# Row maxima of context attention: turned by VectorE and carried by transfers instead of a TensorE product, with another order of the weighted values in the last two entries

## What was changed

The maxima are reduced into `top`, now 128 x 32 with 8 columns in use, in the order of halves before groups. VectorE transposes it in blocks of 32 x 32 into `turned`, and one step later SyncE writes `turned` with four transfers into rows 0 and 64 of the stacked queries. The rows of ones in the stacked keys become rows of -1, so that no negation is needed. The eight products of `shift`, ScalarE's two copies and the identity in fp16 go. Scores of an entry wait for the transfers where they waited for ScalarE's copy. VectorE overwrites `turned` only when the transfers that read its former contents have landed. Apart from that, in steps 30 to 32 the weighted values are formed after every chunk, two chunks behind the scores, where they were formed in pairs.

```diff
-    PER_STEP = {"exp": CHUNKS, "V": 3, "K": 3, "shift": 1, "den": 1, "y": 1}
-    PLAN = {0: [("K", 0)], 2: [("K", 1)], 4: [("K", 2), ("shift", 0)], 6: [("V", 0)],
+    PER_STEP = {"exp": CHUNKS, "V": 3, "K": 3, "den": 1, "y": 1}
+    PLAN = {0: [("K", 0)], 2: [("K", 1)], 4: [("K", 2)], 6: [("V", 0)],
...
-        fills = ((self.ones, 1.0), (self.zeros[:], 0.0), (self.one[:], 1.0), (self.own_head[:], 0.0),
+        fills = ((self.ones, -1.0), (self.zeros[:], 0.0), (self.one[:], 1.0), (self.own_head[:], 0.0),
...
-        top = sb("c0_top", [PT, 8], F16)
-        ident_f16 = sb("c0_ident_f16", [128, 128], F16)
+        top = sb("c0_top", [128, 32], F16)
+        turned = sb("c0_turned", [128, 32], F16)
...
+                if has(s, -1, B - 1):
+                    sp.wait_ge(turned_made, s + 2)
+                    wait_pos(sp, e_ready, CHUNKS * s)
+                    rows = Qst[(u + 1) % SLOTS][0:128:64, :, :, :].rearrange("h g j q -> h g (j q)")
+                    for row in range(0, PT, 32):
+                        end = min(row + 32, PT)
+                        sp.dma_start(rows[:, :, row:end], turned[row:row + 8, 0:end - row]).then_inc(shift_made[h], 16)
...
-            def shift(s, u, i, k):
-                h, unit = u % 2, ("shift", k)
-                pe.wait_ge(top_made, s + 2)
-                if s == -1:
-                    pe.wait_ge(ident_made, 1)
-                units.wait_free(pe, s, h, i, unit)
-                for half in range(2):
-                    for g in range(GROUPS):
-                        mm = nc.tensor.matmul(psE[:, units.slot(h, unit), half, PT * g:PT * (g + 1)],
-                                              top[:, 2 * g + half:2 * g + half + 1].to_broadcast([PT, 128]),
-                                              ident_f16[0:PT, 0:PT], start=True, stop=True)
-                mm.then_inc(ready["shift"], 1)
...
-                    units.wait_read(pe, s - 1, i, ("shift", 0))
+                    pe.wait_ge(shift_made[1 - h], 64 * (s // 2 + 1))
...
-                    if c % TAIL == TAIL - 1:
+                    if s >= B - 2:
+                        at = c - TAIL
+                        if at >= 0 and s < B:
+                            weighted_values(s, u, i, at)
+                        if at < 0:
+                            weighted_values(s - 1, (u - 1) % SLOTS, i, at + CHUNKS)
+                    elif c % TAIL == TAIL - 1:
...
-                            tile, third = 2 * (k // 6) + k % 2, k % 6 // 2
+                            tile, third = GROUPS * (k % 2) + k // 6, k % 6 // 2
...
-                    wait_pos(dve, ready["shift"], s + 2)
-                    nc.vector.tensor_reduce(top[:], thirds[:], AX.X, ALU.max).then_inc(top_made, 1)
+                    nc.vector.tensor_reduce(top[0:PT, 0:8], thirds[:], AX.X, ALU.max).then_inc(top_made, 1)
+                    dve.wait_ge(top_made, s + 3)
+                    if has(s, -1, B - 2):
+                        dve.wait_ge(shift_made[h], 32 * (s + 2 + h))
+                    nc.vector.transpose(turned[:], top[:]).then_inc(turned_made, 1)
...
-            def move_shift(s, u, i, k):
-                h, unit = u % 2, ("shift", k)
-                units.wait_ready(act, s, i, unit)
-                for half in range(2):
-                    row = slice(64 * half, 64 * half + 1)
-                    moved = nc.scalar.activation(Qst[(u + 1) % SLOTS][row, :, :, :],
-                                                 psE[row, units.slot(h, unit), half, 0:BLK].rearrange(
-                                                     "p (g j s) -> p g j s", g=GROUPS, j=2), ACT.Copy, scale=-1.0)
-                moved.then_inc(read["shift"], 1)
```

More of the change, by code:

```diff
@@ L576, in has @@
     def has(kind, s):
-        low, high = {"exp": (0, B), "V": (-1, B - 1), "K": (-3, B - 3), "max": (-2, B - 2), "shift": (-1, B - 1),
+        low, high = {"exp": (0, B), "V": (-1, B - 1), "K": (-3, B - 3), "max": (-2, B - 2),
                      "den": (2, B + 1), "y": (2, B + 1)}[kind]
@@ L585, in count @@
     def count(self, kind, k, s, i):
-        turn = {"exp": s, "V": s + 1, "K": s + 3, "shift": s + 1, "den": i - 1, "y": i - 1}[kind]
+        turn = {"exp": s, "V": s + 1, "K": s + 3, "den": i - 1, "y": i - 1}[kind]
         return self.PER_STEP[kind] * turn + k + 1
@@ L786, in context_attention @@
         den_gathered, rden_made, rden_spread = (sem(f"c0_{n}") for n in ("den_gathered", "rden_made", "rden_spread"))
-        top_made, ident_made = sem("c0_top_made"), sem("c0_ident_made")
+        top_made, turned_made = sem("c0_top_made"), sem("c0_turned_made")
+        shift_made = [sem(f"c0_shift_made{v}") for v in range(2)]
         max_ready, max_read, av_done, o_moved = (sem(f"c0_{n}") for n in ("max_ready", "max_read", "av_done", "o_moved"))
@@ L978, in weighted_values @@
                 mm.then_inc(av_done, 1)
-            make = {"V": values, "K": keys, "shift": shift, "den": denominators, "y": output}
+            make = {"V": values, "K": keys, "den": denominators, "y": output}
             def step(s, u, i):
@@ L1005, in _ @@
             core.wait_small(dve, "c0")
+            nc.vector.memset(top[:], 0.0)
             def queries():
@@ L1064, in _ @@
             core.wait_small(act, "c0")
-            nc.scalar.copy(ident_f16[:], core.ident[:]).then_inc(ident_made, 1)
             act.wait_ge(bo_ready, 1)
@@ L1094, in move_keys @@
                                      ACT.Copy, scale=1.0 / W_SCALE).then_inc(read["K"], 1)
-            def move_shift(s, u, i, k):
-                h, unit = u % 2, ("shift", k)
-                units.wait_ready(act, s, i, unit)
-                for half in range(2):
-                    row = slice(64 * half, 64 * half + 1)
-                    moved = nc.scalar.activation(Qst[(u + 1) % SLOTS][row, :, :, :],
-                                                 psE[row, units.slot(h, unit), half, 0:BLK].rearrange(
-                                                     "p (g j s) -> p g j s", g=GROUPS, j=2), ACT.Copy, scale=-1.0)
-                moved.then_inc(read["shift"], 1)
-            move = {"V": move_values, "K": move_keys, "shift": move_shift}
+            move = {"V": move_values, "K": move_keys}
             def step(s, u, i):
```

## The computation

```python
qh = jnp.einsum('bsd,hdk->bhsk', q, W_q)
kh = jnp.einsum('bsd,hdk->bhsk', k, W_k)
vh = jnp.einsum('bsd,hdk->bhsk', v, W_v)
scores = jnp.einsum('bhqk,bhsk->bhqs', qh, kh) * inv_sqrt_dk
attn = jax.nn.softmax(scores, axis=-1)
ctx = jnp.einsum('bhqs,bhsk->bhqk', attn, vh)
```

## The kernel as it stood

| | before |
|---|---|
| time, median of 3 (lowest to highest) | 1462.32 us (1459.37 to 1465.71) |
| time of the profiled execution | 1463.04 us |
| its span in the trace | 1461.2 us |
| mean granted TensorE clock, of full speed | 0.905 |
| busy: TensorE matmul / VectorE / ScalarE / GpSimd | 84% / 67% / 55% / 35% |

### Profiler output for the unedited kernel

One profiled execution on the slowest core, in us unless ns is written; L12 is line 12 of the kernel. 1 busy time (PEld: TensorE's weight loads), 2 busy tenths in 40 slices (PEclk: granted clock), 3 DMA queues, 4 the chain that ended last, 5 costly groups with the idle time before them and its releaser, 6 DMA issues. The chain is left out here.

```text
span 1461.2 us, 44628 instructions
## 1 busy us (share of the span) xinstructions
PE 1234.3 (84%) x17559; PEld 870.8 (60%) x17559; DVE 981.4 (67%) x2332; ACT 800.0 (55%) x1312; POOL 512.5 (35%) x546
## 2 busy tenths in 40 slices
PE   5895999999999999999986599978968967661895
PEld 2672466666666666666665367756754644351795
DVE  3786788888888888888870556656754533237796
ACT  1563387777777777787765522233544654442122
POOL 4724666666666667766600300003310000012000
PEclk9896599999999999999998599989987998875898
DMA  5201333323333333223210200009203999811301
GB/s 145 64 0 58 111 113 113 113 95 108 99 95 113 113 113 108 94 91 103 92 35 2 87 1 1 0 10 265 71 17 93 271 237 257 212 65 80 90 2 26
DMA packets 61592, 137.43 MB, mean 94 GB/s; under 512 B 24816, under 2 KB 34400, under 8 KB 60544
## 3 DMA queue, kind: packets, MB, share of 16 engines
q1 hardware_dynamic: 61440, 135.18, 31.6%
HBM read 92.65 MB, written 0.95 MB: 64 GB/s over the span
## 5 line engine op out<-in xcount | busy, mean ns | idle before, releaser
L1034 DVE TENSOR_REDUCE c_thirds<-c_ring 112x1 f32<-112x500 f32 x768 | 484.8, 674 | 110.9 <-PE c_ring L917 108.0
L1114 ACT ACTIVATE c_P<-c_psE 125x896 f32<-125x896 f32 x384 | 349.7, 919 | 121.4 <-PE c_psE L960 119.4
L960 PE MATMUL c_psE<-c_Qst,c_Kst 64*125 64x112 f16 x3072 | 169.3, 230 | 17.0 <-ACT c_P L1114 9.1
L972 PE MATMUL c_psO<-c_P,c_V 125*32 125x168 f32 x3072 | 169.6, 314 | 0.0
L960 PEld LDWEIGHTS c_psE<-c_Qst,c_Kst 64*125 64x125 f16 x3072 | 119.1, 135 | 75.3 <-ACT c_P L1114 46.5
L917 PE MATMUL c_ring<-c_Kst,c_Qst 64*112 64x500 f16 x768 | 158.8, 392 | 5.7 <-DVE c_thirds L1034 2.8
L870 POOL TENSOR_TENSOR c_k_hi<-c_keys_f,c_one 128x500 f16<-128x500 f32 x93 | 95.0, 1022 | 194.6 <-ACT c_keys_f L1093 154.1
L679 POOL TENSOR_TENSOR c_ctx_lo<-c_ctx_f,c_ctx_hi 128x500 f16<-128x500 f32 x96 | 109.3, 1139 | 7.5
L975 PE MATMUL c_psO<-c_P,c_V 125*32 125x56 f32 x3072 | 108.7, 214 | 0.0
L873 POOL TENSOR_TENSOR c_k_lo<-c_keys_f,c_k_hi 128x500 f16<-128x500 f32 x93 | 105.6, 1136 | 7.3
L975 PEld LDWEIGHTS c_psO<-c_P,c_V 125*32 125x32 f32 x3072 | 100.4, 111 | 10.3
(11 more groups left out here) (327 smaller groups left out, 2490.7 us busy)
## 6 DMA issues: line engine op xcount, KB each, us to landing
c_ctx_f<-in_ctxT SPq DMA_DIRECT2D x32, 750.0 KB, 4.3
c_Kst<-c_k_hi SPq DMA_DIRECT2D x64, 375.0 KB
c_ctxT<-in_ctxT SPq DMA_DIRECT2D x32, 750.0 KB, 24.6
c_rows<-in_ctx SPq DMA_DIRECT2D x32, 672.0 KB
c_Kst<-c_k_lo SPq DMA_DIRECT2D x32, 375.0 KB
m_spread<-m_flat SPq DMA_DIRECT2D x8, 392.0 KB, 7.4
c_mask<-in_mask SPq DMA_DIRECT2D x32, 82.0 KB
c_rows<-in_ctx SPq DMA_DIRECT2D x32, 78.0 KB
```

Of the source, the lines that this page charges most:

```text
L960: mm = nc.tensor.matmul(psE[0:CHUNK, units.slot(h, unit), half, PT * g:PT * (g + 1)], Kst[u][rows, g, CHUNK * c:CHUNK * (c + 1)], Qst[u][r ...
L972: nc.tensor.matmul(psO[R * g:R * g + R, 0:3, 0:S], V3[:, h, c, g, :], P[:, c % P_SLOTS, g, 0:3 * S], start=(c == 0), stop=(c == CHUNKS - 1 ...
L1034: nc.vector.tensor_reduce(thirds[:, tile, third:third + 1], ring[k % Units.RING][0:PT, 0:THIRD], AX.X, ALU.max).then_inc(max_read, 1)
L1114: nc.scalar.activation(P[:, c % P_SLOTS, :, :].rearrange("p g (a n) -> p a g n", a=2), psE[0:CHUNK, units.slot(u % 2, ("exp", c)), :, 0:2 ...
```

## Forecast, written ahead of the run

TensorE was taken to set the pace in the full steps, busy 97.23 of 100 us. The terms 16 - 1 + 6 + 2 = 23 us, taken from 1462 us, gave 1439 us, range 1430 to 1449 us.

## Timing with the edit

The edit saved 1.7% of the run time.

| | before | after |
|---|---|---|
| time, median of 6 (lowest to highest) | 1461.27 us (1455.13 to 1465.71) | 1435.98 us (1432.93 to 1440.85) |
| span of the profiled execution | 1461.2 us | 1431.2 us |
| mean granted TensorE clock | 0.905 | 0.909 |

The ratio of the times is 0.9833, with a 95% interval of 0.9804 to 0.9862: the kernel became 1.7% faster, by 25.3 us between the medians (1461.27 - 1435.98). One execution in this document, of 1460.33 us with the shift part alone, was in a slower state, and its kernel's ratio and median leave it out.

A forecast was written before the change was run, and what follows sets the result against it.

The forecast's parts named there:

- The gain of the full steps: Full steps: removing eight TensorE shift products saves 0.53 us a step; ScalarE's copies lie beside them; about 30 steps, 16 us.
- That 16 us: Full steps: 0.53 us of TensorE time for the eight shift products, over about 30 steps.
- VectorE's price: Full steps: the added small transpose, a third of a microsecond with its wait, costs only about 1 us in all.
- The tail's sum: Last two entries: 6 us from exponentials following each other chunk by chunk, plus 2 us from avoiding half clock.
- 6 us for the order: Last two entries: chunk by chunk saves up to 0.88 us a pair; 12 pairs, some held by other work.
- 2 us for the clock: Tail: a denser tail may avoid about 10 us at half clock; 2 us as a mean of both cases.
- The way to a slower kernel that was named: Each step: small transfers and SyncE's waits delay maxima by 1 us; with VectorE's work, about 1472 us; chance of slower 0.04.

The follow-up runs named there:

- the shift part alone: The changed kernel with the weighted values formed in pairs again in the last two entries; 1447.38 us, ratio to the kernel before 0.9897.

## Afterwards

### Why the prediction was right in its sum, and where its steps were wrong

**The main cause, as measured.** Nearly all of the 25.3 us comes from two places of the context attention, 22.4 us in the profiles. The full steps became shorter, from 19.64 to 19.09 us on average, 15.8 us in all in the profiles, because the making of the shift left TensorE and ScalarE at once. The tail of the last two entries became 6.6 us shorter, from 49.71 to 43.11 us, because the new order let the exponentials follow each other more closely and kept TensorE's clock at full. With the new way of the maxima alone the full step was 19.08 us; with the new order of the tail alone it stayed at 19.64 us and the tail fell to 43.92 us.

**The gain of the full steps had the right size and the wrong owner.** The prediction took 0.53 us a step for eight TensorE products, times 30, and said that ScalarE's two copies lie beside them. That step failed. With eight products of that shape put back alone, the step was 19.33 us: they account for 0.24 us. (The ten times of that kernel, with a median of 1448.86 us, spread over 15.6 us and give no finer answer.) With two copies put back alone, the step was 19.69 us, all of the old length, and the time 1458.21 us against 1458.93 us before: no gain in the full steps would have been left, had only the products gone. That 16 us came near the measured 15.8 us is luck in part: it holds because the copies went too.

The trace of the kernel before shows the copies' hold, around chunks 4 to 6 (start us, length us):

```profile
611.00 0.59 ACT L1093 ACTIVATE c_keys_f<-c_psE 128x500 f32<-128x500 f32 x1
611.70 1.08 ACT L1101 ACTIVATE c_Qst<-c_psE 1x448 f16<-1x448 f32 x2
612.81 1.73 ACT L1114 ACTIVATE c_P<-c_psE 125x896 f32<-125x896 f32 x2
...
613.40 0.38 PE L917 MATMUL c_ring<-c_Kst,c_Qst 64*112 64x500 f16 x2
613.78 0.27 PE L898 MATMUL c_psE<-c_wv_hi,c_ctx_hi 128*125 128x128 f16 x1
```

The exponential of chunk 5 starts behind the copies and ends at 613.73, and the first values, which need its PSUM slot, start at 613.78. In each of the steps 4 to 27 this distance is 0.05 or 0.06 us; in the changed kernel it is 0.61 to 0.67 us, so there they no longer wait for it. TensorE alone would have come to them about 0.07 us earlier, since other values start 0.31 us after their pair of score tiles and these 0.38 us. So two chains of nearly equal length ran side by side, ScalarE's a little longer, and the old kernel paid once for both and not their sum. ScalarE had only 79 of 100 us busy, but around chunk 4 it had two exponentials of 0.92 us, a move of keys of 0.59 us and copies of 1.08 us (3.51 us) for two chunks that take TensorE 2.93 us in the changed kernel (598.79 to 601.72). With the copies alone put back, TensorE idled 0.60 us before the values; in the kernel before the products filled that time.

A third part went with the shift and was put back by no run: its turn in the order of the two PSUM slots. Before, the scores of chunk 5 took the slot of the last keys and started 0.05 us after ScalarE's move of these ended (611.64 after 611.59), again in each of the steps 4 to 27; so the 0.53 us read from 611.11 to 611.64 was bounded by this wait as well as by the products. In the changed kernel they take the slot of chunk 4 and start 0.56 to 0.64 us before that move ends. What this turn alone would cost is not shown.

**Busy shares could not show it.** TensorE was busy for 97.23 of 100 us before and 97.49 after, with a step that is 2.8% shorter. The Trainium skill, Perfetto Trace Analysis, section Identifying the Most-Contended Engine, says that the matmul busy share is no good measure of how close one is to the roofline, that is, to the engine's peak rate; these two rows agree. The same section calls occupancy, for ScalarE, a fair measure of how close one is to it. Here 79% as a mean over steps hid a local limit, and the measurement decides.

**VectorE's price was about twice the 1 us that was taken off.** The transpose lasts 211 ns. In most steps it is hidden: those steps became 0.65 to 0.67 us shorter. Every fourth step (8, 12 and so on to 24) became only 0.34 to 0.37 us shorter. There VectorE's loop of four steps turns, and in the changed kernel it comes to the new step late:

```profile
402.36 0.21 DVE L1063 STREAM_TRANSPOSE c_turned<-c_top 128x32 f16<-128x32 f16 x1
...
402.98 2.43 DVE L1036 TENSOR_REDUCE c_thirds<-c_ring 112x1 f32<-112x500 f32 x4 [0.41 <-issue]
...
403.36 0.77 PE L925 MATMUL c_ring<-c_Kst,c_Qst 64*112 64x500 f16 x2
```

The idle 0.41 us before 402.98 waits for nothing that the profile shows, and TensorE's pair of score tiles takes 0.77 us instead of 0.38. About 0.3 us in each of the six or so turns is some 2 us, an estimate. The kernels with the products or the copies put back, which have the transpose too, lose about 0.3 us in the same steps. That the loop's turn is the reason is read from where it happens; it wasn't tested.

**The tail's sum, 6 us for the order and 2 us for the clock, came near 6.6 us, though a pair of chunks gained less than half of what was allowed for it.** A pair was to fall by up to 0.88 us and fell by 0.38, from 2.72 to 2.34 us; from the first to the last scores of the last entry the new order brought 0.8 us (13.95 to 13.13). The reading that fits: the slot order is still that of the full steps, so where keys or values would stand between two chunks and are absent, both chunks have the same slot, and the scores of one start 0.05 us after the exponential of the other ends. That was read from the code and the timeline, and not tried. Most of the rest, 5.7 us, lies in the entry before the last (22.90 to 17.24 us from its first scores to those of the last), and with it the clock; no run parts the clock's share of this from the order's. Before, the clock was at 1.2 GHz for about 10 us, after a stretch in which TensorE was often idle; with the order alone it stayed at 2.4 GHz. All four profiled kernels with the new order kept the full clock through the scores of the tail, and both with the old order lost it. With the new way of the maxima alone the clock fell too, and the tail took 54.55 us in the profile, more than before the change. There the two parts of the change do not add: the gain in the full steps came with a loss in the tail. Another execution of that kernel took 1435.73 us, at a mean clock of 0.910 where the profiled one had 0.897, so this need not happen each time. The Trainium skill, TensorE: Matmul & The Clock Gate, section What's actually happening, says that the throttled state is the default and that activity releases it; the profiles agree in direction, with 1.00 where TensorE was busy for 7.65 of 10 us, and 0.72 where it was busy for 6.88 with the same work in the old order. The busy share of the stretch does not decide it alone: from 790 to 800 us the kernel before had 6.13 us busy at 1.00.

**The way to a slower kernel that was named hardly happened.** It was that the small transfers hold back the key stacks (the stacked keys that TensorE reads for scores and maxima), so that the maxima start late. The four transfers of a step occupied SyncE for 2.20 us in a step looked at, ahead of the key stacks. TensorE waited for a key stack for 1.3 us in all between 255 and 690 us, by its weight loads (0.6 us of it by its products).

### What to carry to other kernels

Where a helper result passes through two engines, as a product on one and a copy on the next, put each of them back alone before crediting either: of two chains of nearly the same length each hides the other, and the trace shows hardly a wait (here 0.3 us at most, on weight loads). Look also at which buffer the next work gets once the helper's own turn is gone. Sum a suspected engine's work over the two or three chunks that share its buffers, and not over the stage: here 79% busy over the full steps went with 3.51 us of ScalarE's work for two chunks that take TensorE 2.93 us. When a stage runs out of work at its end, look at the granted clock and at the buffer order that the missing units leave behind.

### What the runs showed of the hardware that was not expected

The issue of a transfer of half a kilobyte or less occupied SyncE's queue for 0.50 us (median of 128), nearly as long as one of 375 KB (0.59 us), so splitting a small write in four cost its queue 2.20 us.

A PSUM slot that TensorE waited for was in use again 0.05 us after ScalarE's read of it ended, step after step: scores behind a move of keys before, and behind an exponential after (611.64 after 611.59; 600.24 after 600.19).

Once the shift was gone, the tail in the old order met two falls of the clock in its profile (0.87 and then 0.72 to 0.50 in stretches of 10 us) instead of one.
